# Two-layer block (long convolution, then ternary feed-forward): a new order of the start, and the first feed-forward tile moved into the last steps of the first stage

## The diff under test

The start becomes one explicit list: the trigonometric tables first, the casts of W_in on ScalarE (`cast`), beta times W_in summed on VectorE (`beta_sum`) with one float32 product per third (`bias`), and the values and first gates of the early tiles between the pieces. The loop starts at step 3, and steps 3 to 10 do nine jobs each instead of eight. Tile 0 of the feed-forward is quantized at the end of step 16 and multiplied by w1 in steps 17 and 18; tile 1 is quantized in step 17. The wait for everything is replaced by waits on single buffers, which are laid over regions that come free earlier; a seventh job buffer (`stg7`) is added. The feed-forward loop begins at s = 1.

```diff
+    tok_tp = dma("sync", tg[0][:], dram["c_trig_p"])
+    tok_ts = dma("sync", tg[1][:], dram["c_trig_s"])
+    tok_bt = dma("sync", beta_s[:], beta_t)
+    tok_gm = dma("sync", gamma_s[:], gamma_t)
+    tok_kT = [dma("sync", stg[3 + k_][:], kT_d[k_]) for k_ in range(2)]
     xload(0)
-    tok_bt = dma("sync", beta_s[:], beta_t)
+    xload(1)
...
-    def third(g, pieces):
-        i, fr = 3, F("ps3")
-        mm = ev = None
-        for c in pieces:
-            p = g * 8 + c
-            for h in range(2):
-                mm = op("tensor", (lambda c, p, h: lambda e: e.matmul(
-                    half(i, h), betab[:, c * 128:(c + 1) * 128],
-                    wst[p % 8][:, h * 512:(h + 1) * 512], start=(c == 0), stop=False,
-                    skip_group_check=True))(c, p, h),
-                    (tok_wst[p], tok_bb, fr if c == 0 else None), inc=(h == 1))
...
+    acc = (stg[5], stg[6], stg[5])
+
+    tok_cast, tok_acc = [None] * 24, [None] * 24
+
+    def refill(p):
+        if p + 8 < 24 and tok_cast[p] and tok_acc[p]:
+            wst_load(p + 8, (tok_cast[p], tok_acc[p]))
+
+    def cast(p):
+        g, c = divmod(p, 8)
+        tok_cast[p] = tok_wg[g] = act(
+            Wg[g][:, c * D:(c + 1) * D], wst[p % 8][:], ACT.Identity,
+            (tok_wst[p], tok_gm, F("tg") if g else None), scale=gamma_s[:, c:c + 1])
+        refill(p)
+
+    def beta_sum(p):
+        g, c = divmod(p, 8)
+        w = wst[p % 8]
+        if c == 0:
+            tok_acc[p] = ts(acc[g][:], w[:], beta_s[:, 0:1], None, OP.mult,
+                            after=(tok_wst[p], tok_bt, F(f"acc{g}")))
+        else:
+            tok_acc[p] = stt(acc[g][:], w[:], beta_s[:, c:c + 1], acc[g][:], OP.mult, OP.add,
+                             (tok_wst[p], tok_acc[p - 1]))
+        refill(p)
+
+    def bias(g):
+        i, fr = rot()
+        mm = None
+        for h in range(2):
+            op("tensor", (lambda h: lambda e: e.matmul(
+                half(i, h), ones_sq[:], acc[g][:, h * 512:(h + 1) * 512], start=True, stop=False,
+                skip_group_check=True))(h), (fr, tok_acc[8 * g + 7], tok_ones), inc=False)
+            mm = op("tensor", (lambda h: lambda e: e.matmul(
+                half(i, h), ones_sq[0:1, :], stg[g][0:1, h * 512:(h + 1) * 512],
+                start=False, stop=True, skip_group_check=True))(h), (tok_bin[g],), inc=(h == 1))
+        tok_beff[g] = act(beff[g][:], ps[i][:], ACT.Identity, (mm,))
+        free[f"ps{i}"] = tok_beff[g]
+        free[f"stg{g}"] = mm
+        if g == 0:
+            free["acc2"] = mm
...
+    def filter_part(k_, n):
...
-    third(0, range(8))
-    proj_v(0)
-    third(1, range(0, 4))
-    step(0)
-    filters(0)
...
-    over = sch.everything()
-
-
-    tok_nw2 = dma("gpsimd", nw2r[:], nw2_r[0, :].partition_broadcast(128), over)
-    wdone = [tuple(tok_wqd[w, n] for n in range(32)) for w in range(2)]
...
+    def up_mm(t, c, i):
+    def up_act(t, c):
+    def up_dve(t, c):
...
-    xp_load(0)
-    quant1(0)
-    for s in range(NT + 2):
...
+    def first_fwd(i):
+        f1 = conv_fwd(0, v_b[(i - 1) % 2], v_b[i % 2], tok_v[i - 1], tok_v[i])
+        free[f"v{(i + 1) % 2}"] = free["v"] = f1[1][1]
+        return conv_prod(0, f1)
+
+    def first_inv(i, p1):
+        gate1(i, *conv_inv(p1))
+
...
+    def step(i, w_a=0, w_b=0, mean=None):
...
+        if i == NALL - 1:
+            xp_load(1)
+        if mean is not None:
+            mean_a(mean)
+        if i == NALL:
+            up_mm(0, 1, rot()[0])
+        if c2:
+            gate2(i - 1, *conv_inv(p2))
+        if done:
+            tok_ln2[i - 2] = ln_tiny("2", i - 2, s2)
+        if i == NALL:
+            free["r1s1"] = F("xr3")
+            free["t2f3"] = F("K1")
+            up_act(0, 1)
+            up_dve(0, 1)
+            up_mm(0, 2, rot()[0])
+            up_mm(0, 3, rot()[0])
+        work(w_a)
+        if done:
+            ln2_norm(i - 2)
+        elif i == 3:
+            xload(5)
+        if c1:
+            proj_gate(i, 2)
+            p1 = first_fwd(i)
+        if i + 1 < NALL:
+            proj_v(i + 1)
+        elif i == NALL - 1:
+            free["r1s0"] = F("xr2")
+            free["t2f2"] = F("K0")
+            up_mm(0, 0, rot()[0])
+            up_act(0, 0)
+        if mean is not None:
+            mean_b(mean)
+        work(w_b)
+        if c1:
+            first_inv(i, p1)
+        if i + 2 < NALL:
+            ln1_stats(i + 2)
+        if i + 1 < NALL:
+            bias_out(i + 1)
+        if i == NALL - 2:
+            xp_load(0)
+            quant1(0)
+        elif i == NALL - 1:
+            up_dve(0, 0)
+            quant1(1)
+        elif i == NALL:
+            up_act(0, 2)
+            up_act(0, 3)
+            up_dve(0, 2)
+            up_dve(0, 3)
+        if c2:
+            project_out(i - 1)
+
+
+    tok_nw1 = []
+    trig_sin()
+    beta_sum(0)
+    beta_sum(1)
+    trig_signs()
+    for p in range(3):
+        cast(p)
+    beta_sum(2)
+    filter_part(0, 0)
+    cast(3)
+    beta_sum(3)
+    filter_part(0, 1)
+    ln1_stats(0)
+    filter_part(0, 2)
+    ln1_norm(0)
+    cast(4)
+    beta_sum(4)
+    filter_part(1, 0)
+    ln1_stats(1)
+    filter_part(1, 1)
+    cast(5)
+    beta_sum(5)
+    filter_part(1, 2)
+    ln1_norm(1)
+    xload(2)
+    xload(3)
+    for p in (6, 7):
+        cast(p)
+        beta_sum(p)
+    bias(0)
+    for p in (8, 9):
+        cast(p)
+        beta_sum(p)
+    proj_v(0)
+    cast(10)
+    beta_sum(10)
+    proj_v(1)
+    ln1_stats(2)
+    for p in (11, 12):
+        cast(p)
+        beta_sum(p)
+    ln1_norm(2)
+    p1 = first_fwd(1)
+    xload(4)
+    for p in (13, 14, 15):
+        cast(p)
+        beta_sum(p)
+    proj_v(2)
+    bias(1)
+    proj_gate(1, 1)
+    ln1_stats(3)
+    first_inv(1, p1)
+    for p in (16, 17):
+        cast(p)
+        beta_sum(p)
+    ln1_norm(3)
+    proj_gate(2, 1)
+    for p in (18, 19):
+        cast(p)
+        beta_sum(p)
+    p1 = first_fwd(2)
+    for p in (20, 21):
+        cast(p)
+        beta_sum(p)
+    proj_v(3)
+    first_inv(2, p1)
+    for p in (22, 23):
+        cast(p)
+        beta_sum(p)
+    tok_bo = dma("gpsimd", bo[:], b_out[0, :].partition_broadcast(128))
+    tok_as = dma("sync", asab[:, 0:1], as_i[0, :].partition_broadcast(128))
+    tok_ab = dma("sync", asab[:, 1:2], ab_i[0, :].partition_broadcast(128))
+    bias(2)
+    proj_gate(2, 2)
+    ln1_stats(4)
+    tok_wo = tuple(dma("gpsimd", Wo[:, c * D:(c + 1) * D], W_out[c * 128:(c + 1) * 128, :])
+                   for c in range(8))
+    tok_boh = ts(bo[:], bo[:], 0.5, None, OP.mult, after=(tok_bo,))
+    bias_out(2)
+    bias_out(3)
+    for k_ in first:
+        job_load(k_)
+    done_sum = [False, False]
+    for i in range(3, NALL + 2):
...
+        if i <= 10:
+            step(i, 3, 6, mean)
+        elif i <= 15:
+            step(i, 3, 5, mean)
+        elif i == 16:
+            step(i, 0, 8, mean)
+        elif i == 17:
+            step(i, 3, 3, mean)
...
+    for s in range(1, NT + 2):
```

More of the change, by code:

```diff
@@ L260, in build_nc @@
     ar.cur = o_wq2
-    stg += [A(f"stg{i}", [128, 1024], F32) for i in range(3, 7)]
+    stg += [A(f"stg{i}", [128, 1024], F32) for i in range(3, 7)] + [stg7]
     ar.cur = o_free + 8 * D * 2
@@ L264, in build_nc @@
     tg += [A(f"tg{i}", [128, 1280], F32) for i in range(2, 5)]
+    ar.cur = o_x2
+    trigk = A("trigk", [128, 3 * 128], F32)
+    gamma_s = A("gamma_s", [128, 8], F32)
+    beta_s = A("beta_s", [128, 8], F32)
+    assert ar.cur <= o_x2 + D * 2
     ar.cur = o_free
     wq2b = A("wq2b", [128, 16 * D], F8)
-    nw2r = A("nw2r", [128, HID], BF16)
-    t1 = A("t1", [128, D], F32)
-    sqj = A("sqj", [128, D], BF16)
-    xq1 = A("xq1", [128, D], BF16)
[L272 to L276, removed]
+    ar.cur = o_free + 8 * D
+    t1 = [A("t1_0", [128, D], F32)]
+    sqj = [A("sqj0", [128, D], BF16)]
+    q16 = [A("q16_0", [128, D], F16)]
+    assert ar.cur == o_free + 8 * D * 2
+    t1.append(A("t1_1", [128, D], F32))
+    sqj.append(A("sqj1", [128, D], BF16))
+    q16 += [A(f"q16_{i}", [128, D], F16) for i in (1, 2)]
+    xp_t += [A(f"xp{i}", [128, D], BF16) for i in (1, 2)]
+    xq2o = [A("xq2o0", [128, D], BF16)]
+    assert ar.cur == o_free + 16 * D * 2
+    nw2r = A("nw2r", [128, HID], BF16)
+    xq2o.append(A("xq2o1", [128, D], BF16))
+    xq1T1 = A("xq1T1", [128, D], BF16)
+    assert ar.cur <= o_free + 24 * D * 2
+    ar.cur = o_K
+    t2f = {2: A("t2f2", [128, D], F32)}
+    ar.cur = o_K + 3 * D * 2
+    t2f[3] = A("t2f3", [128, D], F32)
+    ar.cur = o_beff
+    t2f[0], t2f[1] = (A(f"t2f{i}", [128, D], F32) for i in range(2))
+    ar.cur = o_xr + 2 * D * 4
+    r1s = [A(f"r1s{i}", [128, D], F32) for i in range(2)]
+    ar.cur = o_xn
+    xq1 = A("xq1", [128, D], BF16)
+    xq1T = [A("xq1T0", [128, D], BF16), xq1T1]
+    nw1r = A("nw1r", [128, D], BF16)
+    ar.cur = o_v
     xq2T = [A(f"xq2T{i}", [128, D], BF16) for i in range(4)]
-    xp_t = [A(f"xp{i}", [128, D], BF16) for i in range(3)]
+    assert ar.cur == o_y1
```

(199 more changed lines are left out.)

82 lines of the change are left out of this document (37 added, 45 removed).

## The computation

```python
# x: (4, 4096, 1024); W_in: (1024, 3072); k0, k1: 128 taps; w1: (4096, 1024); w2: (1024, 4096)
def attn(x):
    xn = layernorm(x) * gamma + beta
    v, x1, x2 = split(xn @ W_in + b_in, 3)
    y = causal_conv(v, k0) * x1            # per channel, along the sequence
    y = causal_conv(y, k1) * x2
    return x + (y @ W_out + b_out)

def bitlinear(x, norm_w, w):
    xq = quant_int8_per_row(rmsnorm(x) * norm_w)
    wq = ternary(w, scale=mean(abs(w)))    # of the whole matrix
    return xq @ wq.T

def ffn(x):
    h = square(relu(bitlinear(x, norm1_w, w1))) * act_scale + act_bias
    return bitlinear(h, norm2_w, w2)

x = layernorm(x + attn(x))
out = layernorm(x + ffn(x))
```

## Where the time went without the edit

| | before |
|---|---|
| time, median of 3 runs | 994.01 us (986.08 to 996.32) |
| the profiled execution | 996.1 us, span of its slowest core 994.3 us |
| spans of the cores | 962.2 to 994.3 us |
| TensorE, VectorE, ScalarE, GpSimd busy | 88%, 67%, 62%, 20% |
| chain that ended last | PE 36%, ACT 22%, DMA 19%, DVE 14%, issue 4%, POOL 3% |
| moved by DMA | 141.96 MB, mean 143 GB/s |

### One profiled run, no edit

The page is one execution under the profiler, slowest core; times in us unless marked ns, Lnnn a source line. Parts: engine busy times, 40 slices in busy tenths (PEclk is TensorE's granted clock), DMA queues, the critical chain, the costliest instruction groups (busy, mean ns, idle before and its releaser), DMA issues.

```text
span 994.3 us, 10542 instructions; the slowest of 8 cores (962.2 to 994.3 us)
## 1 busy us (share of the span) xinstructions
PE 877.9 (88%) x3751; PEld 382.2 (38%) x3784; DVE 664.8 (67%) x962; ACT 618.3 (62%) x822; POOL 194.2 (20%) x247
## 2 busy tenths in 40 slices
PE   5799868989999999989436999999999999999976
PEld 2244323334444343433112444444444444444432
DVE  2525465758678776867317778877778788877762
ACT  3132336666777777745527787777777777778751
POOL 2130321224454456635400000000000000000000
PEclk9799988989999999999857999999999999999998
DMA  9979894989999888845530233223333433333322
GB/s 277 213 203 179 212 235 107 229 212 247 271 257 256 232 236 231 237 143 170 147 85 21 54 85 86 75 61 78 71 78 64 86 85 79 74 61 85 69 53 69
DMA packets 154859, 141.96 MB, mean 143 GB/s; under 512 B 124851, under 2 KB 124979, under 8 KB 154678
## 3 DMA queue, kind: packets, MB, share of 16 engines
q0 software_dynamic: 23472, 83.37, 29.0%
q1 hardware_dynamic: 131334, 57.91, 28.2%
HBM read 102.46 MB, written 12.58 MB: 116 GB/s over the span
## 4 chain that ended last, share of the span: by engine, by line
PE 36%; ACT 22%; DMA 19%; DVE 14%; issue 4%; POOL 3%; SPq 0%; DVEq 0%; ACTq 0%; POOLq 0%
PE ps L887 12%; PE ps L839 10%; ACT r1s L303 7%; DMA stg<-w_t 6%; DMA y2T<-y 5%; PE ps L497 5%; ACT sqj L303 4%; DVE Pb L306 4%; ACT t2f L303 4%; PE ps L584 3%; PE ps L448 3%; DMA xnT<-xn 3%; ACT xn L303 3%; DMA xq2T<-xq2o 2%; DVE t2f L306 2%
## 5 line engine op out<-in xcount | busy, mean ns | idle before, releaser
L839 PE MATMUL ps<-wq,xq1T 128*128 128x512 fp8e4 x1024 | 232.9, 385 | 29.2 <-DMA xq1T<-xq 29.2
L497 PE MATMUL ps<-Wg,xnT 128*128 128x512 bf16 x799 | 187.4, 386 | 4.1 <-DMA xnT<-xn 2.8
L839 PEld LDWEIGHTS ps<-wq,xq1T 128*128 128x128 bf16 x1024 | 100.9, 99 | 154.1 <-issue 26.8
L306 DVE TENSOR_TENSOR t2f<-t2f,nw2r 128x1024 f32<-128x1024 f32 x64 | 77.6, 1213 | 80.0 <-ACT sqj L303 79.9
L887 PE MATMUL ps<-wq2a,xq2T 128*128 128x512 fp8e4 x512 | 117.3, 383 | 11.8 <-DMA xq2T<-xq2o 11.8
L497 PEld LDWEIGHTS ps<-Wg,xnT 128*128 128x128 bf16 x816 | 80.7, 99 | 106.3 <-issue 12.8
L887 PE MATMUL ps<-wq2b,xq2T 128*128 128x512 fp8e4 x512 | 113.1, 379 | 0.0
L139 POOL DMA_DIRECT2D stg<-w_t x128 | 71.5, 559 | 189.5 <-ACT stg L303 90.0
L303 ACT ACTIVATE r1s<-ps,ch 128x1024 f32<-128x1024 f32 x64 | 70.4, 1100 | 36.6 <-PE ps L839 36.6
L303 ACT ACTIVATE stg<-stg 128x1024 f32<-128x1024 f32 x64 | 66.9, 1046 | 37.4 <-DMA stg<-w_t 37.1
L557 PE MATMUL ps<-Pb,trig 128*128 128x512 bf16 x258 | 69.2, 391 | 22.1 <-DVE Pb L306 21.6
(11 more groups left out here) (97 smaller groups left out, 1073.7 us busy)
## 6 DMA issues: line engine op xcount, KB each, us to landing
stg<-w_t POOLq DMA_DIRECT2D x128, 512.0 KB, 7.4
wst<-W_in POOLq DMA_DIRECT2D x24, 512.0 KB, 14.1
xr<-x_own SPq DMA_DIRECT2D x16, 512.0 KB, 9.3
out<-outb SPq DMA_DIRECT2D x16, 512.0 KB, 2.9
sc_xp<-xpo SPq DMA_DIRECT2D x16, 256.0 KB, 9.9
xp<-sc_xp SPq DMA_DIRECT2D x16, 256.0 KB, 3.3
Wo<-W_out POOLq DMA_DIRECT2D x8, 256.0 KB, 15.2
xr<-x_halo SPq DMA_DIRECT2D x2, 512.0 KB, 8.3
```

Source lines behind the costliest of these rows:

```text
L306: return op("vector", lambda e: e.tensor_tensor(out, a, b, o), after)
L497: mm = op("tensor", (lambda h, c: lambda e: e.matmul(half(i, h), xnT[j % 3][:, c * 128:(c + 1) * 128], Wg[g][:, c * D + h * 512:c * D + (h ...
L839: mm = op("tensor", (lambda dc, h, o: lambda e: e.matmul(half(i, h), xq1T[t % 2][:, dc * 128:(dc + 1) * 128], wq1[:, o:o + 512], start=(dc ...
```

## Forecast, written ahead of the run

The prediction took the middle as bound by TensorE, with loads perhaps setting the pace in the nine-job steps. From 994 us it took 40 (seam) and 25 (head) and added 8 (middle): 937 us, range 918 to 960.

## On the chip

Run time went up by 1.6%.

The changed kernel took 1008.13 us (median of 4 runs, 1003.95 to 1009.8), against 992.33 us for the kernel before in the same count: 1.016 times as long, with an interval of 1.009 to 1.022. The profiled execution has a span of 1007.8 us on its slowest core. Runs in which the cores of one die show a lower granted clock and a longer time than the others are left out of every ratio.

The account below looks back on a forecast made before the run.

Parts of the forecast that it names:

- 40 us less at the seam: End of the convolution stage: tile 0's quantization and blocks moved into steps 16 to 18 save 40 us of TensorE's 46 us gap.
- 25 us less in the head: Head: TensorE loses 45.8 us of float32 bias products, so step 3 starts some 25 us earlier, at about 97 us.
- 8 us more in the middle: Steps 3 to 10: nine jobs raise the traffic by about a tenth, loads may set the pace; 8 us given back.
- the 5 us that the prediction let come back: Seam: some 5 us return because tile 0's four blocks sit in the steps, half of them filling the last transpose's wait.
- The way to a slower time that the prediction named: Loads and in-order queues delay head and nine-job steps by 4 us, step 16's quantization blocks VectorE and ScalarE; about 1005 us; slower 0.03.

## Afterwards

### Why the prediction was wrong

It forecast 937 us, 57 us less than before: 40 us less at the seam, 25 us less in the head, 8 us more in the middle. The kernel took 1008 us, 1.6% more than before. The direction was wrong. The stages are cut at products of TensorE and given as means of the eight cores: the head runs to the first product with W_out, the middle from there to the last W_out product of tile 15, the seam on to the first product with w2, and the rest is the feed-forward stage. By this cut the kernel lost 13.4 us instead of gaining 57 us. Of these 70.4 us the seam missed 26.9, the head 24.3, the middle 13.9, and 5.3 were in no term.

**Why it got slower: the middle paid for weight jobs that the head no longer did.** A weight job loads 512 KB of the feed-forward weights and sums or rounds them. The kernel before does eight of the 128 jobs in step 2, while the head is still running. The change has no such step and gives steps 3 to 10 nine jobs instead of eight. The prediction took the middle as bound by TensorE, because TensorE was busy for 39.1 of 40 us, and put the price of the ninth jobs at 8 us. The middle grew by 21.9 us, from 295.8 to 317.7 us, and all of it stands in the nine-job steps: steps 4 to 10 grew from 156.5 to 179.5 us, steps 11 to 16 went from 136.1 to 135.1 us. With eight jobs done in the head again, and eight in each step, the middle took 297.1 us. With the first four loads issued earlier and nine jobs kept it stayed at 317.1 us, and with the same jobs split in another way over the steps it did not fall (323.4 us). Seven jobs left the middle by the repair, so the 20.6 us that it gave back come to 2.9 us for each. That the loads, and not TensorE, set the pace of the kernel before showed when all loads but the first into each buffer were cut to an eighth: its middle fell from 295.8 to 273.9 us, with nearly every step at 20.7 us. TensorE's busy share had hidden this: the 39.1 us of 40 held 179 products, and with the loads cut 187 products fitted into 40 us. In the changed kernel the same cut gave back 29 us, but its middle was still 14.8 us longer than that of the kernel before, 9.3 us of it in step 8. So the loads are not the whole price of the ninth job.

**The head gained nothing, where 25 us were forecast.** The term counted the 45.8 us of float32 products that leave TensorE as if nothing else held the head. They left, yet step 3 began 2.7 us later (its first product at 116.3 us instead of 113.6 us), and the first product with W_out came 0.7 us earlier, with seven jobs fewer done. With eight jobs put back into the new head, so that it did as many as the old one, it took 154.7 us, 8 us more than the old one. What stands on the new path is a list in which each engine waits for another. TensorE waited 10.0 us for the transpose of tile 3. VectorE's last two weight sums stood behind the product that waited, so the bias product of the last third came at 102.9 us. GpSimd, held for 47 us at a sum ahead of the job loads, left the DMA engines idle from 100 to 120 us. The granted clock was 0.66 in that window, where the kernel before had 1.00. At the end TensorE waited 13.8 us for a transpose behind job loads (10.4 us before, core 0); with the loads cut in the kernel before that wait was gone and its head took 131.7 us instead of 146.5 us. Issuing the first four job loads 50 us earlier and nothing else did not help (1.013 times the time before, against 1.016): TensorE then waited 16.4 us for the transpose of tile 3. How much each of these waits costs the new head was not tried.

**The seam gained 13.1 us, where 40 us were forecast.** The mechanism was right: the first product with w2 came 17.6 us after the last output projection instead of 54.8 us, a gain of 37.2 us. The term that failed is the 5 us that the prediction let come back for tile 0's blocks inside the steps: steps 17 and 18 grew by 24.2 us, from 38.1 to 62.3 us. Tile 0's quantization was issued on ScalarE behind eight jobs, and VectorE's program put it ahead of the attention's own products; TensorE stood idle 12.3 us, then 5.3 us, and 7.8 us behind the last residual (core 0). With the quantizations issued ahead of those jobs, and two late reductions behind the residual, the seam fell by a further 10.5 us. The way to a slower time that the prediction named, with about 1005 us, had the in-order queues and the nine-job steps in it, and came within 3 us; it got three chances in a hundred.

**The feed-forward stage lost 5.3 us that no term held.** Moving some small tensors left nearly every large buffer starting 64 bytes lower, counted modulo 512 bytes, than in the kernel before. Each transpose of the feed-forward stage then took 3.2 us to land instead of 2.8 us (core 0), and a tile 28.5 us instead of 28.1 us. With only the addresses put back the stage took 438.0 us, that of the kernel before 437.7 us, and the whole 1.001 times the time before. The Trainium skill, in "DMA: Bandwidth & Descriptors", section "How a descriptor splits into AXI transactions", says that a descriptor which does not start on a multiple of 256 bytes begins its first transaction below its start. The trace agrees in direction, with the 0.4 us, but no run shows the transactions.

With all three repairs, addresses, jobs in the head and quantizations ahead, the kernel took 0.984 times the time before (0.978 to 0.990). Two things stay open: where the rest of the 15 us stands that the addresses alone gave back, and what the new head could reach with its list in another order; neither was tried. One limit stands behind the loads: with nine jobs a step the first rounding falls into the step that computes its scale, and the step after it took 30.0 us even with the loads cut. With whole loads, moving it out of that step saved nothing in total.

### What to carry to other kernels

When work is moved out of a stage, list what else ran in that stage's shadow: here eight weight jobs lost their place, and the next stage grew by 21.9 us, more than the 13.8 us gained in the head and at the seam. A busy share of 98% does not say which engine sets the pace; cut the loads and look at the step. When work is moved into a stage that looks free, ask what it is queued behind: here the moved work cost 24.2 us instead of 5. When tensors are moved to save space, print the start addresses of all buffers before and after.

### What the runs showed of the hardware

A start address 64 bytes off cost 0.3 to 0.5 us of each DMA transpose of a 128 by 1024 bf16 tile (to landing, core 0: 3.0 and 3.2 us, and 2.7 us for both kinds with only the addresses put back). A transpose issued behind job loads landed much later: 20.1 us after its issue in the head of the kernel before, and 4.7 us with the loads cut. In the head without the float32 products the granted clock was lower. Two times of the same pair of bias products in the changed kernel, from TensorE's timeline:

```profile
66.94 1.02 PE L492 MATMUL ps<-stg,ones_sq 128*128 128x512 f32 x2
...
102.85 2.07 PE L492 MATMUL ps<-stg,ones_sq 128*128 128x512 f32 x2 [3.83 <-DVE stg L344]
```

The first ran at a granted clock of 1.00 (66 to 71 us), the second at 0.54 (102 to 111 us), close to the lower of the two levels, 1.2 GHz, and took twice as long. Before it TensorE was busy for 9.0 us of the 20 us from 80 to 100 us.
